# The value product of a pair of query tiles moved one tile later in a merged TensorE order

### What does this kernel compute?

```python
xn = _layernorm(x)                                   # x: 4 x 2048 x 2048, f32
# attention
q, k, v = heads(xn @ Wq + bq), heads(xn @ Wk + bk), heads(xn @ Wv + bv)
scores = jnp.einsum('bhqd,bhkd->bhqk', q, k) / jnp.sqrt(jnp.float32(2048))
attn = jax.nn.softmax(jnp.where(causal, scores, -jnp.inf), axis=-1)
out = jnp.einsum('bhqk,bhkd->bhqd', attn, v)
attn_out = out.transpose(0, 2, 1, 3).reshape(4, 2048, 2048) @ Wp + bp
# experts: 2 shared, 16 routed with the top 4 by sigmoid(xn @ centroids.T) + bias
shared = einsum(relu(xn @ shared_w1 + b1), shared_w2) + b2        # width 1408
routed = sum over experts e of relu(xn @ w1[e] + b1) @ w2[e] * gating[:, e]
return x + attn_out + (xn + shared + routed)
```

### What does the change do?

In the filler list the value product of the pair that ends with tile n-2 used to stand right behind the transposes of tile n-2. Now the product of the pair that ends with tile n-3 stands between the first chunk of scores of tile n (and the normalisation of tile n-1) and the remaining chunks. The loop runs one step longer, for the last product. The number and kind of the groups are unchanged; the merge with the routed list and the rotation of banks are computed from the new order by the same rules.

```diff
-    for n in range(H * OWN + 2):
+    for n in range(H * OWN + 3):
         h, i = divmod(n, OWN)
         if n < H * OWN:
             chunks = [("qk", h, i, c) for c in range(nchunks(i))]
             out += chunks[:1]
-            out += [("nm",) + divmod(n - 1, OWN)] if n > 0 else []
+        out += [("nm",) + divmod(n - 1, OWN)] if 1 <= n <= H * OWN else []
+        if n >= 3 and (n - 3) % 2:
+            h3, i3 = divmod(n - 3, OWN)
+            out += [("av", h3, i3 // 2)]
+        if n < H * OWN:
             out += chunks[1:]
-        elif n == H * OWN:
-            out += [("nm", H - 1, OWN - 1)]
-        if n >= 2:
-            h, i = divmod(n - 2, OWN)
-            out += [("tp", h, i, b) for b in range((2 * i + 2 + 7) // 8)]
-            out += [("av", h, i // 2)] if i % 2 else []
+        if 2 <= n < H * OWN + 2:
+            h2, i2 = divmod(n - 2, OWN)
+            out += [("tp", h2, i2, b) for b in range((2 * i2 + 2 + 7) // 8)]
     return out
```

### What does the profiler show before the change?

One profiled execution on the slowest core, in us unless ns is written; L12 is line 12 of the kernel. 1 busy time (PEld: TensorE's weight loads), 2 busy tenths in 40 slices (PEclk: granted clock), 3 DMA queues, 4 the chain that ended last, 5 costly groups with the idle time before them and its releaser, 6 DMA issues.

```text
span 3224.6 us, 39345 instructions; the slowest of 8 cores (3094.5 to 3224.6 us)
## 1 busy us (share of the span) xinstructions
PE 2371.9 (74%) x12768; PEld 1156.1 (36%) x12768; DVE 875.6 (27%) x1968; ACT 630.3 (20%) x1286; POOL 1210.4 (38%) x1270
## 2 busy tenths in 40 slices
PE   0035579988989989998978863777777677642988
PEld 0012234434434444444434432433434343321433
DVE  3323001111111111111110132555555555514411
ACT  2220111111111111111111131334343344301000
POOL 0002245545545554555544432343434344102200
PEclk9967789999989999999989987889999899976999
DMA  7981448799796796879999877191955112088962
GB/s 177 217 176 40 85 92 172 144 172 183 131 182 130 141 188 116 175 129 181 182 181 193 154 149 165 40 221 42 209 133 141 42 51 69 34 221 232 277 139 69
DMA packets 288330, 465.66 MB, mean 144 GB/s; under 512 B 167238, under 2 KB 184006, under 8 KB 274310
## 3 DMA queue, kind: packets, MB, share of 16 engines
q0 software_dynamic: 178608, 299.89, 52.4%
q1 hardware_dynamic: 109528, 163.24, 16.1%
HBM read 1336.57 MB, written 92.88 MB: 443 GB/s over the span
## 4 chain that ended last, share of the span: by engine, by line
PE 49%; DMA 18%; issue 9%; DVE 9%; another core or an unknown queue 6%; ACT 5%; SPq 3%; POOL 1%; DVEq 0%; ACTq 0%; POOLq 0%
DMA xg<-xn_rows,tokx 10%; PE ps L503 9%; PE ps L475 9%; PE ps L383 8%; PE ps L521 7%; PE ps L396 6%; PE ps L405 3%; DVE nmx L919 2%; PE ps L441 2%; ACT prob L640 2%; DVE prob L949 2%; SPq L1209 1%; DMA W<-wr,widx 1%; DMA gth<-y_rows,slot 1%
## 5 line engine op out<-in xcount | busy, mean ns | idle before, releaser
L1078 POOL DMA_INDIRECT W<-wr,widx x1034 | 1024.3, 991 | 1158.6 <-PE ps L503 465.1
L503 PE MATMUL ps<-W,hT 128*128 128x512 bf16 x2068 | 525.1, 395 | 10.8 <-issue 8.6
L475 PE MATMUL ps<-W,xgT 128*128 128x512 bf16 (+1 forms) x2256 | 529.5, 376 | 0.0
L383 PE MATMUL ps<-xTo,ring 128*128 128x512 bf16 x1024 | 248.3, 403 | 93.1 <-DMA ring<-wq 50.9
L475 PEld LDWEIGHTS ps<-W,xgT 128*128 128x128 bf16 x2256 | 224.9, 101 | 220.3 <-issue 32.4
L640 ACT ACTIVATE prob<-ps,nmx 128x512 bf16<-128x512 f32 (+1 forms) x320 | 205.4, 645 | 412.8 <-DVE nmx L919 345.2
L503 PEld LDWEIGHTS ps<-W,hT 128*128 128x128 bf16 x2068 | 200.2, 101 | 229.7 <-issue 48.2
L919 DVE TENSOR_REDUCE nmx<-ps 128x1 f32<-128x512 f32 (+1 forms) x320 | 194.8, 631 | 94.3 <-PE ps L417 45.6
L521 PE MATMUL ps<-wcr,hs 128*128 128x512 bf16 x704 | 164.2, 392 | 31.1 <-DMA wcr<-wc 17.6
L383 PEld LDWEIGHTS ps<-xTo,ring 128*128 128x128 bf16 x1024 | 104.2, 103 | 229.8 <-issue 125.3
L521 PE MATMUL ps<-wcr,outT 128*128 128x512 bf16 x512 | 113.3, 384 | 89.2 <-DMA outT<-od 89.2
(11 more groups left out here) (163 smaller groups left out, 2021.7 us busy)
## 6 DMA issues: line engine op xcount, KB each, us to landing
y_rows<-ybuf SPq DMA_DIRECT2D x47, 1024.0 KB
wcr<-wc POOLq DMA_DIRECT2D x36, 512.0 KB, 12.9
W<-wr,widx POOLq DMA_INDIRECT x1034
xst<-xin SPq DMA_DIRECT2D x16, 1024.0 KB, 7.3
W<-wr POOLq DMA_DIRECT2D x22, 512.0 KB
wsr<-ws POOLq DMA_DIRECT2D x22, 512.0 KB
ring<-wq POOLq DMA_DIRECT2D x16, 512.0 KB
wvb<-wv POOLq DMA_DIRECT2D x4, 2048.0 KB
```

The lines of the kernel that those rows point to most:

```text
L383: m = pe.matmul(ps[b][:], ring[r % 2][:, dc, :], src[:, dc, o:o + 512], start=(dc == 0), stop=(dc == NCH - 1))
L475: m = pe.matmul(ps[c][:, 0:w], xgT[:, dc, :], W[:, o:o + w], start=False, stop=(dc == NCH - 1))
L503: m = pe.matmul(ps[q][:], hT[:, fc, :], W[:, o:o + 512], start=(fc == 0), stop=(fc == FCH - 1))
L1078: po.indirect_dma_start(out=W[:, j * 2048:(j + 1) * 2048], out_offset=None, in_=d_wr[j], in_offset=bass.IndirectOffsetOnAxis(ap=widx[:, u: ...
```

### How fast was the old version?

| | |
|---|---|
| median of 3 runs | 3298.37 us (3262.61 to 3299.07) |
| the profiled execution's own time | 3226.11 us |
| its span on the slowest core (core 3) | 3224.6 us |
| spans of all cores | 3094.5 to 3224.6 us |
| PE busy | 2371.9 us (74%) |
| weight loads (PEld) busy | 1156.1 us (36%) |
| DVE busy | 875.6 us (27%) |
| ACT busy | 630.3 us (20%) |
| POOL busy | 1210.4 us (38%) |
| HBM read | 1336.57 MB |
| first to last value product (L441) | 1903 to 2811 us |

### Did it help?

The kernel now needs 3.2% less time.

The changed kernel took 3188.14 us (median of 4 runs) against 3280.49 us for the kernel before (median of 4). Its ratio to the kernel before is 0.9681, interval 0.959 to 0.9773, so it is 3.2% faster. Ratios compare only executions in which neither die ran longer at a lower clock (means of 3149.9 and 3253.6 us here), and since the profiled execution of the changed kernel isn't one of them, it is read on the cores of its better die, 0 to 3, and set against the same cores of before. In a later set, beside other runs of the kernel before, the ratio was 0.9683 (0.9607 to 0.9758).

What follows compares the result with a forecast made beforehand. TensorE was taken to set the pace in the attention stretch, standing still whenever a group wasn't ready. From 3298.4 us, terms of 40, 20 and 8 us took off 68 us: 3230 us, between 3175 and 3290.

Steps and rivals of the forecast that it cites:

- The product's stops: TensorE ahead of the value product: scores and routed groups put there cover the copies of pT, 40 us less over 54 stops.
- the count of routed groups: Between the last transposes and the value product: a routed group in about half of the cases, 1.02 us each.
- side assumption: Transposes' copies to pT: the rotation of banks leaves the same ones to ScalarE; no size given.
- The clock: TensorE's matmuls behind long stops run slower; an estimated 0.4 us for each stop shortened gives 20 us.
- The banks: Transposes waiting for PSUM banks: exponentials run under the product and free banks sooner, perhaps 8 of 45.8 us.
- The way to the other side: Product delays its tile's later scores, so pT copies are late; stops return at transposes and scores: 3315 us, slower 0.04.

### Why the prediction held, and what it left out

The time came out where it was forecast, faster and inside the range: 3188 us for a forecast of 3230 us between 3175 and 3290. As a ratio the forecast was 0.979 and the measurement 0.968; the executions that make up this ratio (mean 3149.9 us) lie below the range, as those of the kernel before (3253.6 us) lie below the 3298.4 us from which the forecast started. The forecast took 68 us off, where the ratio means about 104 us. Its sum had three terms: shorter stops of TensorE ahead of the value product (40 us), less low clock behind such stops (20 us), and shorter waits of the transposes for PSUM banks (8 us). In the attention stretch of core 0, which shrank by 130 us in one profile (846.2 to 715.8 us) and by 117 us in a second, they measured 59, 40 and 22 us. What the sum left out is that the list that was changed also orders VectorE.

**Main cause.** TensorE stood still behind the last transposes of each pair, waiting for their copies from PSUM to pT. The change puts the first scores of the next tile there, and 28 more routed groups over the 64 products (81 instead of 53 in the program's own list). The waits for pT fell from 113.9 to 54.8 us on core 0. With TensorE's new order alone, and VectorE's copy out of the product kept ahead of the normalisation, the stretch took 766.6 us: 80 of the 130 us. The other 37 to 51 us come from VectorE's order. With the copy behind the normalisation VectorE no longer stands waiting at it (16.8 us, against 102.1 us with the copy ahead and 141.9 us in the kernel before), the exponentials wait less for the row maxima (313.5 us against 360.1), and TensorE waits 59 us instead of 80 for PSUM banks that the exponentials hold. The whole times of core 0 bear the split out: on average 81 us less than the kernel before beside it where only TensorE's order took effect (9 executions), and 119 us less with the whole change (4 executions, on another chip). With a routed group put between transposes and product and nothing else, the waits for pT fell nearly as far (57.3 us), but the waits for banks rose from 65.5 to 86.3 us and the stretch gained 59 us.

**The product's stops: 40 us forecast, 59 us measured.** The mechanism was right: work put ahead of each product covers the copies. So was the count of routed groups (one in half of the cases assumed, 0.44 more for each product in the list; 53 stood there before). The work between the last transposes and the product, read from the trace of core 0, grew from 53.3 to 97.4 us, or from 0.83 to 1.52 us for each product, while the time between them hardly fell (169.3 to 162.4 us). The inserted work alone so makes up 44 us, near the 49 us that the forecast worked out before it cut them to 40. Of the rest, 7 us is this shorter time, and about 10 us is idle time that now stands ahead of the inserted groups. The forecast's side assumption, that ScalarE keeps the same copies to pT, holds: by the two lists it has the same 82 of the 192.

**The clock: 20 us forecast, 40 us measured.** TensorE's busy time for the same 4129 matmuls went from 624.1 to 583.5 us. With TensorE's new order alone it went to 607.7 us, 16 us less: so the forecast was near for the order that it looked at, and the other 24 us (17 in the second profile) came with VectorE's order. That stops cost clock is shown by the run that filled them with matmuls whose result is thrown away: the granted clock rose from 0.92 to 0.97 and the real work took 45 us less. But by itself this was worth 17 us in the stretch and nothing measurable in the whole (ratio 0.9992, 0.9912 to 1.0072), while the waits for banks rose from 65.5 to 94.9 us. The Trainium skill, TensorE: Matmul & The Clock Gate, section "A second HAM failure mode: psum-queue depth-cycling", tells of a kernel with matmuls of 512 columns, cycling through PSUM banks, in which short idles between groups of matmuls make the clock swing between its two levels and cost throughput between the bursts. The trace agrees: a routed matmul took 390 ns on average before and 364 ns when only the stops were filled.

**The banks: 8 us forecast, 22 us measured, but not by the mechanism named.** The idle time before the transposes and scores fell from 84.0 to 62.3 us. The forecast gave as its reason that exponentials run under the product when it stands between the first scores and the rest. With the product in that place and the copy out of it ahead of the normalisation, this idle time was 85.5 us, no less than before. So this step failed; that the term had the right sign was luck. The gain came from VectorE's order, which the sum didn't look at: in the kernel before the copy out of the product had held up the row maxima and the normalisation behind it. VectorE starts its instructions in order in these traces: with the copy ahead, it was idle for 1.39 us at one copy and the normalisation started only behind it. The Trainium skill, PSUM — Partial Sum Buffer, section "Engine vs sequencer instructions", calls the queues of ScalarE, VectorE and GpSimd strict FIFO; the trace agrees.

**The way to the other side** was that the product would delay the later scores, and the stops would return at the transposes and scores. It exists: with the product behind all scores of the next tile the waits for pT were 2.1 us, but those for banks 98.8 us, and the one time that can be compared (0.980 of the kernel before, core 0 67 us faster) gives back part of the gain. Another, which the prediction didn't name, is VectorE's copy itself: with only VectorE's order changed, TensorE waited 74.3 us for the product's bank and the stretch grew to 953.9 us. In the changed kernel no wait for the product's bank shows on core 0, and the waits for the exponentials' banks are shorter than before.

What stays open: how much of the 37 to 51 us of VectorE's order is the earlier normalisation and how much the earlier row maxima behind it, for the two weren't separated. The splits of the stretch rest on one profile of each kernel, two of the changed one, and have no interval of their own.

### What carries over to other kernels?

When one list orders all engines, moving a group moves it in each engine's queue: read the idle time ahead of it on every engine, and ask which ready work stands behind an instruction that waits. Put other work between a producer's last step and its consumer, but watch the next buffer, here the PSUM banks: with more work in between, the waits for pT went from 54.8 to 2.1 us and those for banks from 59.2 to 98.8 us. Idle time that ends in a lower clock can cost more than its length, but raising the clock alone gained 17 us of the 45 us that it took off the matmuls.

### What was not expected of the hardware?

Matmuls that do nothing useful cost nothing measurable: with five extra ones ahead of each of the 64 value products, 320 in all (79.0 us busy in the 315 that the trace has in the stretch), the ratio was 0.9992 (0.9912 to 1.0072). They ran mostly in stops (the waits for pT fell from 113.9 to 33.1 us), and the granted clock of the stretch rose from 0.92 to 0.97.
